# Row maxima transposed once per half into rows 96 to 127 of the queries, and the engines' orders redone

## The chip, the cores and the metric

The kernel runs on all 8 cores of one Trainium2 chip. The 16 sequences of the input are split over the cores, two per core ("batch" 0 and 1 below); the weights are the same on every core. The metric is the device time in microseconds of the slowest core. Within a core five engines run side by side and meet only at semaphores: TensorE (PE, with its weight loads PEld), VectorE (DVE), ScalarE (ACT), GpSimd (POOL) and SyncE (SP), whose queue issues DMA transfers.

## What is computed

```python
x = x + attention(layernorm(x), ctx, ctx, Wc, bc)     # x: 16 x 128 x 256, ctx: 16 x 128 x 64
x = x + ffn(layernorm(x), ...)

# attention: 16 heads of 16, in 4 groups that share keys and values (both are ctx)
scores = einsum('bghsd,bgtd->bghst', qh, kh) / sqrt(16)
out    = einsum('bghst,bgtd->bghsd', softmax(scores), vh) @ Wc.T + bc

# ffn: 128 experts, each a mix of 8 shared bases
probs  = softmax(xt @ w_router);  topk_p, topk_idx = top_k(probs, 4)
basis  = silu(xt @ w_gate) * (xt @ w_up)              # 256 -> 8 x 128
mix    = p / sum(p),  p = amplitudes[..., 0]**2 + amplitudes[..., 1]**2
out    = (sum over the 4 of weight * scale * mix[expert] @ basis) @ w_down
       + (silu(xt @ shared_w_gate) * (xt @ shared_w_up)) @ shared_w_down
```

## The kernel before

All of a core's work is one straight program per engine, in an order written out by hand at the end of each engine's block; semaphores tie the engines together. Nothing loops over data: each batch is one tile of 128 rows by 256 columns.

**Precision.** A float32 number is split into a rounded part and a rest (hi and lo), and products are made as hi·hi + hi·lo + lo·hi. For the queries, the three parts stand side by side in `q_parts`: per head 16 columns hi, 16 lo, 16 hi again, and (before) 16 more of which the first holds the row's maximum. `k_parts` holds hi, hi, lo, and a column of -1 that meets the maximum, so that the product is score minus maximum. `transpose_q` turns four blocks of `q_parts` at a time into a PSUM bank, and `evacuate_qT` copies the bank into `qT`. The weights `w_all` are split in five pieces (0: gate half 0, 1: up half 0, 2: gate half 1, 3: up half 1, 4: the shared expert) by `weight_hi(i)` and `weight_lo(i)`; which engine does a piece is a matter of the written order.

**Attention.** A batch has four units: half h (0, 1) times pair p (0, 1). For unit v, `max_scores` (L705) makes the raw scores with queries as rows, and `maxima` (L1081, DVE) takes their maxima over the keys and writes them into column 48 of each block of `q_parts`. When both units of a half are done, `transpose_q_max` (L719) transposes the same four blocks again, now with the maxima, and `evacuate_q_max` (ACT L490 and L495, DVE L1008 for batch 1's half 1) copies the whole bank into `q_maxT`. `scores` (L734) multiplies it with `kT`, `exps` is the exponential, `values` (L753) the product with the values, `transpose_values`, `reciprocal`, `divide`, `transpose_attn`, `evacuate_attnT` and `project` (L784) follow. `add_bias` (L1073) makes x minus its mean plus the bias, which `seed_y` (L777) puts into the bank that `project` adds to.

**Feed-forward.** `y_full`, `y_hi`, `y_lo` give the split input; `gate`, `up`, `up_quarter` and `shared_in` (all L818) are its products, three matmuls of 512 columns per half of the contraction. For batch 0 `variance2` (L1128), `rsqrt2` on POOL (L381), `copy_logits`, `best_logits`, `exp_logits`, `choose` (L1155), and on PE `transpose_chosen` (L807) and `mix_experts` make the coefficients that `basis` (L1192) needs.

The start of TensorE's program holds 22 products that only keep it busy (`keep_warm`) and two times two more (`bridge`). The DMA queue of SP issues x of batch 0, ctx, Wc, x of batch 1, the bias and then the weights.

Of the kernel before, what the change touches and what calls it, by code (L numbers as in the profile page):

```python
# [29 lines left out]
P = 128  # L30
# [3 lines left out]
DH = 16  # L34
# [10 lines left out]
def build(nc, x, ctx_in, wc, bc, w_router, w_gate, w_up, w_down, amplitudes, expert_scale,  # L45
# [12 lines left out]
    UNITS = PAIRS * HALVES  # L58
    HALF_K = K // 2
# [4 lines left out]
    CONSTS = 4 * B  # L64

    with ExitStack() as stack:
# [12 lines left out]
        def f32(ap):  # L79
            return ap.bitcast(F32)  # L80
# [41 lines left out]
        q_parts = two("q_parts", [P, 2 * PER_GROUP, 2, 4 * DH], F32R)  # L122


        k_parts = two("k_parts", [P, PAIRS, 3, P], F32R)
# [3 lines left out]
        q_maxT = two("q_maxT", [P, PAIRS, PER_GROUP, S], F32R)  # L129
# [65 lines left out]
        ident_step, const_made, k_zeroed = sem("ident_step"), sem("const_made"), sem("k_zeroed")  # L195
# [9 lines left out]
            sem("stats_done"), sem("moments_done"), sem("var_done"), sem("rstd_done"), sem("centered"), sems("xcb_done"))  # L205
        normed_done = sem("normed_done")
        q_hi_done, q_lo_done, q_again_done = sems("q_hi_done"), sems("q_lo_done"), [sems(f"q_again_done{h}") for h in range(HALVES)]
# [50 lines left out]
        def k_place(n, first, count):  # L258

            blocks = k_parts[n][:, :, :, :].rearrange("t p b r -> t (p b r)").rearrange("t (g r) -> t g r", r=P + P // 2)  # L260
            return blocks[:, :, first * DH:(first + count) * DH].rearrange("t g (u d) -> t g u d", d=DH)
# [34 lines left out]
        def _(sp):  # L296
            sp.dma_start(rows[:, 0, :], x[0]).then_inc(x_loaded[0], 16)
            sp.dma_start(ctx_sb[:, :, :], ctx_in.rearrange("b t d -> t b d")).then_inc(ctx_loaded, 16)
            sp.dma_start(wc_sb[:, :, :], wc.rearrange("(m p) d -> p m d", p=P)).then_inc(wc_loaded, 16)
            sp.dma_start(rows[:, 1, :], x[1]).then_inc(x_loaded[1], 16)  # L300
# [18 lines left out]
        def _(pool):  # L319
# [32 lines left out]
            def q_again(h):  # L352
                pool.wait_ge(q_hi_done[1], h + 1)
# [48 lines left out]

            rsqrt(0)
            k_lo(0)
            k_lo(1)
            rsqrt(1)
            copy_values(0)
            q_again(1)
# [4 lines left out]
            weight_lo(1)  # L413
# [3 lines left out]
            split_down_lo()  # L417
            sum_to_four(0)
            split_shared_lo(0)
# [7 lines left out]
        def _(act):  # L427
            def q_hi(n, h):
# [4 lines left out]
                                     scale=rstd[n][:, 0:1]).then_inc(q_hi_done[n], 1)  # L433

            def q_again_second(h):

                act.wait_ge(rstd_done, 2)
                act.wait_ge(centered, 2)
                nc.scalar.activation(q_place(1, h, 2), half_of(xc[1], h), ACT.Copy,
                                     scale=rstd[1][:, 0:1]).then_inc(q_again_done[h][1], 1)  # L440
# [957 lines left out]
```

## Time and profile before

| | |
|---|---|
| time before, median of 3 (range) | 47.44 us (47.25 to 47.66) |
| the profiled execution, its own time | 47.62 us |
| its span on the slowest core, core 0 | 45.5 us |
| spans of the other cores | 44.6 to 45.3 us |
| PE, weight loads beside it | 40.6 us (89%), 32.6 us (72%) |
| DVE, ACT, POOL busy | 35.7 us (78%), 28.0 us (62%), 22.5 us (49%) |
| chain that ended last, by engine | PE 74%, DVE 8%, DMA 6%, issue 3% |

Times in the trace count from the first instruction of the core. "Idle before" is how long an engine stood still ahead of a row, and `<-` names what released it. The time of the execution is 2.1 us above the span; that part does not show in the trace. A row "xN" joins N instructions that follow one another; operations overlap at their ends, so the distance between starts is what one costs its engine, a little less than its length.

### The profile page before, as it was taken

The page shows a single profiled execution, that of the slowest core. Times are in us where ns is not written, and L with a number is a line of the kernel's source. Part 1 is how long each engine was busy: PE and PEld are TensorE (multiplying, and loading weights), DVE is VectorE, ACT ScalarE, POOL GpSimd, SP SyncE. Part 2 cuts the span into 40 slices and gives each one's busy share as a digit, 9 for nine tenths or more (in the row PEclk, how much of TensorE's full clock was granted, in tenths as well). Part 3 has the DMA queues.
Part 4 walks back from the last instruction along what each step waited for, and adds up shares of the span by engine and source line. Part 5 has one row for each costly group of instructions (what it writes and reads, how often), then busy time and mean ns, then how long its engine had stood idle before and what let it go on. Part 6 is the DMA issues. An engine that isn't in the chain of part 4 may idle for free.

```text
span 45.5 us, 977 instructions; the slowest of 8 cores (44.6 to 45.5 us)
## 1 busy us (share of the span) xinstructions
PE 40.6 (89%) x280; PEld 32.6 (72%) x280; DVE 35.7 (78%) x136; ACT 28.0 (62%) x66; POOL 22.5 (49%) x30
## 2 busy tenths in 40 slices
PE   3999379999999988899999999999999999999700
PEld 2777179889949464783878998787887788999300
DVE  1959679999999899598489809999989598996210
ACT  3900657899996995997795555996915800842000
POOL 3201350639399999910001999360073799592000
PEclk9999999999999999999999999999999999999998
DMA  0297378898999988620000000000000000000302
GB/s 0 68 132 249 53 186 147 185 182 198 357 387 320 238 202 264 181 80 7 0 0 0 0 0 0 0 14 0 0 0 0 0 0 0 0 0 0 115 28 87
DMA packets 3876, 4.19 MB, mean 92 GB/s; under 512 B 800, under 2 KB 2848, under 8 KB 3872
## 3 DMA queue, kind: packets, MB, share of 16 engines
q1 hardware_dynamic: 3872, 4.14, 34.8%
q8 instruction: 2, 0.03, 0.3%
q14 instruction: 2, 0.02, 0.2%
HBM read 3.88 MB, written 0.26 MB: 91 GB/s over the span
## 4 chain that ended last, share of the span: by engine, by line
PE 74%; DVE 8%; DMA 6%; issue 3%; ACT 1%; POOL 1%; ACTq 0%
PE bank L818 31%; DMA rows<-in_x 6%; PE bank L705 5%; PE bank L734 4%; PE bank L784 4%; PE bank L753 4%; PE bank L692 4%; PE bank L895 3%; DVE xcb L1073 3%; PE bank L719 2%; PE bank L800 2%; PE bank L900 2%; PE bank L663 2%; PE bank L680 1%; DVE q_maxT L1008 1%
## 5 line engine op out<-in xcount | busy, mean ns | idle before, releaser
L818 PE MATMUL bank<-w_hi,yT_hi 128*128 128x512 f32 (+1 forms) x22 | 9.3, 421 | 0.0
L818 PE MATMUL bank<-w_hi,yT_lo 128*128 128x512 f32 (+1 forms) x22 | 8.3, 376 | 0.0
L818 PE MATMUL bank<-w_lo,yT_hi 128*128 128x512 f32 (+1 forms) x22 | 8.2, 375 | 0.0
L364 POOL TENSOR_TENSOR w_lo<-w_all,w_hi 128x1024 fp32r<-128x1024 f32 x3 | 7.1, 2379 | 0.1
L1081 DVE TENSOR_REDUCE q_parts<-bank 128x4 fp32r<-128x512 f32 x8 | 5.2, 682 | 0.3 <-PE bank L705 0.2
L381 POOL TENSOR_TENSOR rstd<-var,neg_half 128x2 f32<-128x2 f32 x2 | 2.3, 1154 | 6.2 <-DVE var L1128 6.2
L565 ACT ACTIVATE tanh_g<-bank,rstd 128x512 f32<-128x512 f32 x4 | 2.7, 684 | 3.8 <-PE bank L818 3.8
L652 PE MATMUL bank<-const-bfloat16-1.0 128*128 128x256 bf16 x22 | 4.2, 378 | 0.8 <-PEq L1385 0.8
L818 PEld LDWEIGHTS bank<-w_hi,yT_lo 128*128 128x128 f32 x22 | 4.1, 188 | 0.8
L818 PEld LDWEIGHTS bank<-w_hi,yT_hi 128*128 128x128 f32 x22 | 4.2, 189 | 0.8
L1192 DVE SCALAR_TENSOR_TENSOR bases<-bank,coeff,gated 128x128 f32<-128x128 f32 x16 | 4.4, 343 | 0.4
L818 PEld LDWEIGHTS bank<-w_lo,yT_hi 128*128 128x128 f32 x22 | 4.2, 190 | 0.4
L652 PEld LDWEIGHTS bank<-const-bfloat16-1.0 128*128 128x128 bf16 x22 | 2.9, 136 | 1.8 <-issue 0.7
L501 ACT ACTIVATE probs<-bank 128x512 f32<-128x512 f32 x7 | 3.9, 597 | 0.5 <-PE bank L734 0.5
L535 ACT ACTIVATE w_hi<-w_all 128x1024 fp32r<-128x1024 f32 x4 | 4.1, 1056 | 0.0
L734 PE MATMUL bank<-q_maxT,kT 128*128 128x256 f32 x16 | 3.7, 314 | 0.2 <-DVE q_maxT L1008 0.2
L705 PE MATMUL bank<-kT,qT 128*128 128x256 f32 x16 | 3.5, 311 | 0.0
L329 POOL TENSOR_TENSOR rstd<-var_eps,neg_half 128x1 f32<-128x1 f32 x2 | 1.2, 580 | 4.5 <-DVE var_eps L1031 4.5
L734 PEld LDWEIGHTS bank<-q_maxT,kT 128*128 128x128 f32 x16 | 2.4, 188 | 1.3 <-DVE q_maxT L1008 0.5
L692 PE MATMUL bank<-ident_r,q_parts 128*128 128x128 f32 x16 | 2.0, 247 | 1.0 <-ACT q_parts L468 1.0
L1178 DVE SCALAR_TENSOR_TENSOR gated<-tanh_g,bank 128x512 f32<-128x512 f32 x4 | 2.7, 678 | 0.1
L370 POOL TENSOR_TENSOR down_lo<-down_sb,down_hi 128x512 fp32r<-128x512 f32 x1 | 1.3, 1287 | 2.9 <-ACT down_hi L539 2.9
(146 smaller groups left out, 103.4 us busy)
## 6 DMA issues: line engine op xcount, KB each, us to landing
w_all<-in_L_ffn_w_gate SPq DMA_DIRECT2D x2, 512.0 KB, 10.1
w_all<-in_L_ffn_w_up SPq DMA_DIRECT2D x2, 512.0 KB, 11.3
rows<-in_x SPq DMA_DIRECT2D x2, 128.0 KB, 3.5
wc_sb<-in_L_xattn_Wc SPq DMA_DIRECT2D x1, 256.0 KB, 4.4
w_all<-in_L_ffn_shared_w_gate SPq DMA_DIRECT2D x1, 256.0 KB, 9.6
w_all<-in_L_ffn_shared_w_up SPq DMA_DIRECT2D x1, 256.0 KB, 9.9
down_sb<-in_L_ffn_shared_w_down SPq DMA_DIRECT2D x1, 256.0 KB, 7.6
out<-out_sb SPq DMA_DIRECT2D x2, 128.0 KB, 1.7
```

Of the source, the lines that this page charges most:

```text
L364: nc.gpsimd.tensor_tensor(piece(w_lo, i), piece(w_all, i), f32(piece(w_hi, i)), ALU.subtract).then_inc(w_lo_done[i], 1)
L501: nc.scalar.activation(probs[n][v][:, :, :].rearrange("t x s -> t (x s)"), ps_score[v % 2][:, :], ACT.Exp, scale=SCORE_SCALE).then_inc(pro ...
L535: nc.scalar.activation(piece(w_hi, i), piece(w_all, i), ACT.Copy).then_inc(w_hi_done[i], 1)
L565: nc.scalar.activation(tanh_g[half][n][:, :], ffn_bank(n, "gate", half)[:, :], ACT.Tanh, scale=rstd2[n][:, 1:2]).then_inc(tanh_done[n], 1)
L652: nc.tensor.matmul(dst[:, 0:W // 2], ones[:, 0:P], ones[:, 0:W // 2], start=True, stop=True)
L692: t = nc.tensor.transpose(ps_q[h][:, (2 * p + j) * S:(2 * p + j + 1) * S].bitcast(F32R), q_block(n, h, p, j), ident_r[:, :])
L705: t = nc.tensor.matmul(ps_max[p][:, 2 * T * j:2 * T * (j + 1)], qT[n][:, h, 2 * p + j, :], kT[:, n, p, :, :].rearrange("r a t -> r (a t)") ...
L734: t = nc.tensor.matmul(ps_score[p][:, 2 * S * a:2 * S * (a + 1)], kT[:, n, p, a, :], q_maxT[n][:, h, 2 * p:2 * p + 2, :].rearrange("r j s ...
L818: t = nc.tensor.matmul(ffn_bank(n, what, half)[:, 0:width], l[n][:, c, :], r[:, c, col:col + width], start=(c == 0 and i == 0), stop=(c == ...
L1081: nc.vector.tensor_reduce(places[:, p, :, :, 3 * DH], ps_max[p][:, :].rearrange("s (j a t) -> s j a t", a=2, t=T), AX.X, ALU.max).then_inc ...
L1178: nc.vector.scalar_tensor_tensor(out=gated[half][n][:, :], in0=tanh_g[half][n][:, :], scalar=1.0, in1=ffn_bank(n, "gate", half)[:, :], op0 ...
L1192: nc.vector.scalar_tensor_tensor(out=bases[n][:, k, :], in0=src, scalar=coeff[n][:, k:k + 1], in1=gated[half][n][:, i * I:(i + 1) * I], op ...
```

## The change

1. The maxima get a tile of their own, `maxes`, 128 by 128 per half, zero but for columns 96 to 103. `maxima` writes there. `transpose_max` transposes that one block instead of four.
2. `q_parts` shrinks from 64 to 48 columns a head, so `transpose_q` gives 96 rows; `qT` keeps rows 96 to 127 for the maxima, and `q_maxT` is gone. `place_maxima` writes these 32 rows for the four heads of a half at once, the transposed maxima times a 0/1 `mask` that keeps each head's own two rows. `scores` reads `qT`; `max_scores` reads rows 0 to 95 of it.
3. `place_maxima` is one DVE operation (32 partitions by 512) for (batch 0, half 1) and (1, 0), and four ACT operations (32 by 128) for (0, 0) and (1, 1).
4. `mask` is one small reduction on DVE; the columns of -1 in `k_parts` take four small memsets a batch instead of one.
5. ctx is issued from ACT's queue, and SP's queue has x of batch 1 second, ahead of Wc.
6. `bridge` is gone, and the written orders of all engines are new.

```diff
-        q_parts = two("q_parts", [P, 2 * PER_GROUP, 2, 4 * DH], F32R)
+        q_parts = two("q_parts", [P, 2 * PER_GROUP, 2, 3 * DH], F32R)
+        maxes = two("maxes", [P, HALVES, P], F32R)
+        mask = sb("mask", [P, PER_GROUP])
...
-            sp.dma_start(ctx_sb[:, :, :], ctx_in.rearrange("b t d -> t b d")).then_inc(ctx_loaded, 16)
+            sp.dma_start(rows[:, 1, :], x[1]).then_inc(x_loaded[1], 16)
             sp.dma_start(wc_sb[:, :, :], wc.rearrange("(m p) d -> p m d", p=P)).then_inc(wc_loaded, 16)
-            sp.dma_start(rows[:, 1, :], x[1]).then_inc(x_loaded[1], 16)
...
+            nc.scalar.dma_start(ctx_sb[:, :, :], ctx_in.rearrange("b t d -> t b d")).then_inc(ctx_loaded, 16)
...
+            def place_maxima(n, h):
+
+                act.wait_ge(q_max_ps[n], h + 1)
+                act.wait_ge(consts_made, CONSTS + 1)
+                for b in range(PER_GROUP):
+                    t = nc.scalar.activation(qT[n][ROWS:P, h, b, :], ps_qmax[ROWS:P, 0:S], ACT.Copy,
+                                             scale=mask[ROWS:P, b:b + 1])
+                t.then_inc(q_max_done[h][n], 2)
...
-                for p in range(PAIRS):
-                    for j in range(2):
-                        t = nc.tensor.transpose(ps_qmax[:, (2 * p + j) * S:(2 * p + j + 1) * S].bitcast(F32R),
-                                                q_block(n, h, p, j), ident_r[:, :])
-                t.then_inc(q_max_ps[n], 1)
+                nc.tensor.transpose(ps_qmax[:, 0:S].bitcast(F32R), maxes[n][:, h, :], ident_r[:, :]).then_inc(q_max_ps[n], 1)
...
-                                         q_maxT[n][:, h, 2 * p:2 * p + 2, :].rearrange("r j s -> r (j s)"),
+                                         qT[n][:, h, 2 * p:2 * p + 2, :].rearrange("r j s -> r (j s)"),
...
+            def place_maxima(n, h):
+
+                dve.wait_ge(q_max_ps[n], h + 1)
+                dve.wait_ge(consts_made, CONSTS + 1)
+                shape = [P - ROWS, PER_GROUP, S]
+                nc.vector.tensor_tensor(qT[n][ROWS:P, h, :, :], ps_qmax[ROWS:P, 0:S].rearrange("r (u s) -> r u s", u=1).to_broadcast(shape),
+                                        mask[ROWS:P, :].rearrange("r (b u) -> r b u", u=1).to_broadcast(shape),
+                                        ALU.mult).then_inc(q_max_done[h][n], 2)
```

What the orders do is seen at three places. On DVE, from batch 1's first maxima on (`bank3` and `bank4` hold raw scores, `bank0` the transposed maxima), before:

```order
L1013 CAST qT1<-bank2 128x512
L1081 TENSOR_REDUCE q_parts1<-bank3 128x2x2
L1081 TENSOR_REDUCE q_parts1<-bank4 128x2x2
L1242 BN_STATS bias_stats<-bias_bc 128x6
L1004 COPY valuesT0<-bank1 128x256
L1246 BN_AGGR bias_mean<-bias_stats 128x2
L1081 TENSOR_REDUCE q_parts1<-bank3 128x2x2
L1081 TENSOR_REDUCE q_parts1<-bank4 128x2x2
L1073 SCALAR_TENSOR_TENSOR xcb0<-bias_bc,bias_mean,xc0 128x256
```

and now:

```order
L1057 TENSOR_REDUCE maxes1<-bank3 128x4
L1065 TENSOR_TENSOR qT0<-bank0,mask 32x512
L1057 TENSOR_REDUCE maxes1<-bank4 128x4
L1057 TENSOR_REDUCE maxes1<-bank3 128x4
L1227 BN_STATS bias_stats<-bias_bc 128x6
L1065 TENSOR_TENSOR qT1<-bank0,mask 32x512
L1231 BN_AGGR bias_mean<-bias_stats 128x2
L1057 TENSOR_REDUCE maxes1<-bank4 128x4
L1048 SCALAR_TENSOR_TENSOR xcb0<-bias_bc,bias_mean,xc0 128x256
```

The cast of `qT1` and the copy of `valuesT0` went to ACT, and two `place_maxima` stand in their stead. Further down on DVE, from the end of batch 0's attention to the split of its feed-forward input, now (L1071 and L1076 are `reciprocal` and `divide`, L1041 is `weight_lo(1)`, L1099 `y_lo`; before, the cast of `q_maxT1` stood behind the first `divide`, and `weight_lo(2)` where `weight_lo(1)` is):

```order
L1071 RECIPROCAL den_rec0<-bank7 128x8
L1076 TENSOR_TENSOR attn0<-bank7,den_rec0 128x2x4x16
L993 COPY attnT0<-bank1 128x128
L1041 TENSOR_TENSOR w_lo<-w_all,w_hi 128x2x512
L1086 SCALAR_TENSOR_TENSOR attn_w0,attn_mean0<-attn0,wbar 128x256
L1093 TENSOR_SCALAR x1_mean0<-attn_mean0,moments0,bias_mean 128x1
L1099 TENSOR_TENSOR yT_lo0<-yT0,yT_hi0 128x128
L1048 SCALAR_TENSOR_TENSOR xcb1<-bias_bc,bias_mean,xc1 128x256
L1071 RECIPROCAL den_rec1<-bank1 128x8
L1105 BN_STATS stats20<-bank2 128x6
L1099 TENSOR_TENSOR yT_lo0<-yT0,yT_hi0 128x128
```

`weight_lo(1)` and batch 0's mean of the attention now stand ahead of `y_lo(0, 0)`. On POOL (L359 or L360 is `weight_hi`, L364 or L365 `weight_lo`), before:

```order
L359 TENSOR_TENSOR w_hi<-w_all,const-float32-1.0 128x2x512
L364 TENSOR_TENSOR w_lo<-w_all,w_hi 128x2x512
L339 COPY v_ones1<-ctx_sb 128x4x16
L364 TENSOR_TENSOR w_lo<-w_all,w_hi 128x2x512
L381 TENSOR_TENSOR rstd20<-var20,neg_half 128x2
L364 TENSOR_TENSOR w_lo<-w_all,w_hi 128x2x512
```

and now:

```order
L360 TENSOR_TENSOR w_hi<-w_all,const-float32-1.0 128x2x512
L365 TENSOR_TENSOR w_lo<-w_all,w_hi 128x2x512
L340 COPY v_ones1<-ctx_sb 128x4x16
L360 TENSOR_TENSOR w_hi<-w_all,const-float32-1.0 128x2x512
L365 TENSOR_TENSOR w_lo<-w_all,w_hi 128x2x512
L382 TENSOR_TENSOR rstd20<-var20,neg_half 128x2
```

POOL's second `weight_lo` was piece 1, right behind the first split; it is now piece 2, which waits for ACT's `weight_hi(2)`, and POOL makes `weight_hi(1)` ahead of it (ACT did). On PE the first product of the feed-forward is now `up(0, 0, 0)` (it was `gate(0, 1, 0)`), `seed_y(1)` moved from ahead of `values(1, 1)` to behind `gate(0, 0, 0)`, and `transpose_chosen(0)` stands behind `gate(0, 1, 1)`.

## Rows read from the trace of the kernel before

**Rows 1.** Cores: span in us, mean granted TensorE clock.
```profile
core 0: 45.5 us, clock 0.996
```

**Rows 2.** Chain that ended last, in time order: start us, length us, what.
```profile
6.00 0.51 PE bank L692 x4
...
7.18 0.24 PE bank L656 x2
...
9.68 0.41 PE bank L719 x4
...
15.10 0.02 issue
...
18.39 0.50 PE bank L734 x2
...
20.86 0.37 PE bank L777 x2
...
22.39 0.71 PE bank L818 x3
...
31.18 0.11 PE bank L807
...
42.48 0.45 PE bank L900 x2
```

**Rows 3.** Timeline, VectorE: start us, length us, line, operation, count, idle before.
```profile
8.22 1.28 DVE L1081 TENSOR_REDUCE q_parts<-bank 128x4 fp32r<-128x512 f32 x2
...
13.68 0.40 DVE L1004 COPY valuesT<-bank 128x256 f32<-128x256 f32 x1
...
17.46 0.27 DVE L1091 TENSOR_TENSOR attn<-bank,den_rec 128x128 f32<-128x128 f32 x1
17.66 0.67 DVE L1008 CAST q_maxT<-bank 128x512 fp32r<-128x512 f32 x1
...
23.47 0.39 DVE L1101 SCALAR_TENSOR_TENSOR attn_w<-attn,wbar 128x256 f32<-128x256 f32 x1
```

**Rows 4.** Waits: who waited for whom, us in total, times, longest.
```profile
DVE q_parts L1042 <- POOL rstd L329: 0.5, 1, 0.5
...
DVE qT L1061 <- PE bank L692: 0.3, 1, 0.3
```

**Rows 5.** Timeline, GpSimd and VectorE where their operations meet.
```profile
14.46 2.39 POOL L364 TENSOR_TENSOR w_lo<-w_all,w_hi 128x1024 fp32r<-128x1024 f32 x1
...
15.73 1.40 DVE L1073 SCALAR_TENSOR_TENSOR xcb<-bias_bc,bias_mean,xc 128x256 f32<-128x256 f32 x1
...
19.40 0.47 DVE L1073 SCALAR_TENSOR_TENSOR xcb<-bias_bc,bias_mean,xc 128x256 f32<-128x256 f32 x1
...
24.73 1.22 DVE L1066 TENSOR_TENSOR w_lo<-w_all,w_hi 128x1024 fp32r<-128x1024 f32 x1
...
24.89 1.61 POOL L381 TENSOR_TENSOR rstd<-var,neg_half 128x2 f32<-128x2 f32 x1 [5.34 <-DVE var L1128]
...
29.67 0.70 POOL L381 TENSOR_TENSOR rstd<-var,neg_half 128x2 f32<-128x2 f32 x1 [0.82 <-DVE var L1128]
```

**Rows 6.** Timeline, ScalarE copies and splits; GpSimd's first split of weights.
```profile
10.14 0.65 ACT L495 ACTIVATE q_maxT<-bank 128x256 fp32r<-128x256 f32 x2
...
12.49 1.89 POOL L359 TENSOR_TENSOR w_hi<-w_all,const-float32-1.0 128x1024 fp32r<-128x1024 f32 x1 [0.75 <-DMA w_all<-in_L_ffn_w_gate]
...
22.15 2.00 ACT L535 ACTIVATE w_hi<-w_all 128x1024 fp32r<-128x1024 f32 x2
...
24.16 0.28 ACT L516 ACTIVATE attnT<-bank 128x128 f32<-128x128 f32 x1
```

**Rows 7.** Timeline, VectorE: batch 0's second variance and its chosen experts.
```profile
24.60 0.22 DVE L1128 SCALAR_TENSOR_TENSOR var<-var_scale,moments,var_shift 128x3 f32<-128x3 f32 x1
...
29.51 0.28 DVE L1155 SCALAR_TENSOR_TENSOR chosen<-replaced,expo 128x128 f32<-128x128 f32 x1
```

**Rows 8.** DMA queue of SyncE: issue us, length us.
```profile
2.15 0.47 SPq L300 DMA_DIRECT2D rows<-in_x  x1
```

## Prediction: what the change does to the time

> **What bounds the kernel now.** I read the spans first: the slowest core takes 45.5 us at a clock of 0.996 [rows 1], so the clock costs nothing. The chain in order of time comes next, and there the reader should see three stretches [rows 2]. Up to 6.00 us TensorE has nothing to do that counts. From 6.00 to 15.10 it is on the chain without a break, and so it is again from 18.39 until its last product ends at 42.93 (42.48 + 0.45). Between 15.10 and 18.39 it isn't: 3.3 us belong to VectorE. What is taken from TensorE ahead of 15.10 therefore gains nothing by itself; the time of the kernel is set by when attention hands over to the feed-forward (first product at 22.39), plus 20.5 us of TensorE work behind it. I then read the timeline of VectorE over the gap, and that of GpSimd beside it.
>
> The gap has a cause that the two timelines show together [rows 5]. `add_bias(0)` starts at 15.73 and takes 1.40 us; the same operation for batch 1 takes 0.47. GpSimd's `weight_lo(0)` runs from 14.46 to 16.85. If VectorE waits for it, 16.85 - 15.73 = 1.12 us is waiting and 0.28 is work. The mirror case: `rsqrt2(0)` on GpSimd takes 1.61 us beside VectorE's `weight_lo(4)` (24.73 to 25.95), and 0.70 where none runs. So I take it that a VectorE operation with both inputs in SBUF and a GpSimd operation exclude each other for their whole length. The Trainium skill ("SBUF — State Buffer", who interferes with whom) says the same of VectorE operations with two SBUF inputs, and that whichever starts first keeps the shared port to its end; by that rule, the trace agrees.
>
> **TensorE: removed and moved.** Four groups of four transposes become four single ones. The group at 9.68 holds the chain for 0.41 [rows 2]; 12 of 16 transposes at a quarter of that are at most 1.2 us, and 0.9 by groups that cost 0.30. The four bridge products go too, 2 x 0.24 = 0.48. All of it lies ahead of 18.39. `seed_y(1)`, 0.37, moves from ahead of 22.39 to behind the first product. Contracting 96 rows instead of 128 streams the same columns, so I cost it at nothing.
>
> **VectorE up to `add_bias(0)`.** It is the engine that matters there. Gone: the cast of batch 1's query bank (the same shape as the 0.67 one at 17.66), one values copy (0.40), and one `q_hi` (about 0.24). New: `q_again(0)` and one `q_hi` for batch 1 (0.24 each), the mask, and two `place_maxima`. The trace shows no 32-partition operation on 512 columns; it lies between a copy of 256 (0.40) and a maximum over 512 (1.28 for two, 0.60 from start to start) or the cast of 512 (0.67) [rows 3]. I take 0.65, since columns set the length of the rows there. The mask has 8 columns: 0.06 to 0.3, I take 0.15. Added 0.24 + 0.24 + 0.15 + 1.30 = 1.93, removed 1.31: 0.6 more. Against it stands the idle time that batch 1's early statistics can fill: 0.5 for the first rsqrt and 0.3 for the first query transposes [rows 4]. They cancel: the maxima end and `add_bias(0)` is due at 15.5 to 15.9, as before (15.73). The price of filling is that batch 0's first queries are split behind batch 1's statistics, and their transposes start near 6.4 instead of 6.00. x of batch 1 must have landed by 4.5; it is issued near 1.2 instead of 2.15 [rows 8]. Should it be half a microsecond late, that is hidden, as everything ahead of `add_bias(0)` is, by up to the 1.12 us that it then waits for GpSimd. Without that cover each such delay would cost in full.
>
> **ScalarE.** Four copies of 32 by 128 replace one of 512. The nearest row is a copy of 128 x 128 from PSUM, 0.28 [rows 6]: 4 x 0.28 = 1.1 us if nothing overlaps, 0.7 if starts are 0.15 apart, against 0.65 before. For batch 0's half 0 that is up to 0.5 us later for the first scores, again ahead of the waiting `add_bias(0)`. For batch 1's half 1 it replaces VectorE's cast of 0.67, which was the last thing ahead of 18.39; ScalarE has done it by about 17.3.
>
> **The end of the gap.** GpSimd's `weight_lo(0)` depends on the landing of the weights (12.49 - 0.1) [rows 6], so it still ends at 16.85, or up to 0.5 earlier. `add_bias(0)` ends at 17.13. Then reciprocal 0.15, divide 0.27 [rows 3], and both again: 17.95. TensorE transposes and seeds meanwhile, and takes batch 1's unit 2 at 18.15, not at 18.39. Behind 18.39 the old order needed 4.00 us to 22.39; `seed_y(1)` (0.37) and one attention transpose (0.27, now ahead) drop out, and the first pair runs without its fill (0.50 against 0.24). That leaves 3.1 to 3.4, so TensorE is there at 21.25 to 21.5.
>
> VectorE must have the split input ready. GpSimd's `weight_hi(1)` starts near 17.19 and ends at 19.1 (1.89). Then on VectorE: `weight_lo(1)` 1.22, the weighed mean 0.39 [rows 3] + 0.2, `y_lo(0, 0)` 0.25: 21.15. Both meet near 21.3. Bounds: 20.8 if GpSimd's chain is 0.5 earlier, 21.7 if handovers add up.
>
> **Sum.** First product 22.39 -> 21.3 is -1.1; `seed_y(1)` behind it +0.37; the rest of TensorE's work is the same set of products. That is -0.7 on a span of 45.5, and on this execution's own time 47.62 - 0.7 = 46.9. The execution lies 0.18 above the median of the runs, so the forecast in their terms is 46.75.
>
> **The rivals.** *(a) The routing comes late; no change.* Batch 0's second variance ends at 24.8 and its chosen experts at 29.8, 5.0 later [rows 7], and TensorE wants them at 31.18, 8.8 behind its first feed-forward product. In the new order it wants them 8.0 behind, at 29.3. Meanwhile GpSimd's `weight_lo(2)` would run from about 22.2 to 24.6, and square, variance and weighed mean on VectorE (two SBUF inputs each) stand until it ends. The variance is then ready at 24.9 and the chosen experts at 29.9, unless `rsqrt2(0)` is spared its 0.9 of waiting (1.61 - 0.70): 29.0. TensorE stalls 0 to 0.7. With 0.7 the gain is gone: 47.4. For it: VectorE's list there is no shorter than before. Against: the wait for the port need not repeat.
>
> *(b) A wait takes the place of the one removed; slower.* `weight_lo(2)` on GpSimd is released by ScalarE's `weight_hi(2)`, 1.0 us (2.00 for two [rows 6]) behind the copies of batch 1's values. That is 20.7 for the products, 21.2 for the copies, 22.2. VectorE's `y_lo(0, 1)` has both inputs in SBUF and comes behind `y_lo(0, 0)`, `add_bias(1)` 0.3, a reciprocal 0.15 and statistics 0.4: at 22.05. If it is ahead, it costs nothing. If GpSimd gets in first, it stands until 22.2 + 2.38 = 24.6, and with it both divides of batch 1, so that TensorE waits for `transpose_attn(1, 0)` from 23.2 until 25.1: +1.9. Then -0.7 + 1.9 = +1.2: 48.65. The margin is 0.15 us, less than my sum can vouch for; but both sides hang on the same chain, which makes them drift together. By the Trainium skill ("SBUF — State Buffer", who interferes with whom), whichever operation is first has the port to its end, so it is just this race.
>
> *(c) A larger gain.* The weights are issued 0.5 us earlier. If the first piece lands so much earlier, GpSimd's chain, `add_bias(0)`, `weight_lo(1)` and the first product all come 0.5 earlier: 46.25; if the feed-forward also keeps pace, down to 46.0.
>
> *(d) The change doesn't do what it says:* four small copies cost ScalarE as much as one large one, or more, and two `place_maxima` cost VectorE what the casts did. This I already assume; the sum has no gain from it but the place of the last cast.
>
> **Chances.** Forecast 0.42 (46.4 to 47.0), (c) 0.15, (a) 0.25, (b) 0.13, and 0.05 for a front so late that it eats the cover (47.9 and more). What a measurement can tell from no change is 1%, 0.47 us. Faster by over 1% (under 46.97): 0.57; within: 0.26; slower: 0.17. The range 46.1 to 47.9 leaves out the far end of (c), 0.05, and (b) with the late front, about 0.15; the forecast's own range is 46.4 to 47.0.
>
> **What would show it.** `place_maxima` on VectorE at 0.6 to 0.7, four on ScalarE in 0.7 to 1.1; query transposes start near 6.4; `add_bias(0)` again long (over 1 us) beside `weight_lo(0)`, which ends near 16.85; first feed-forward product near 21.3; no break of TensorE's chain behind it. Wrong, if `y_lo(0, 1)` or batch 0's second variance ends within 0.3 us of the end of a `weight_lo` on GpSimd, and TensorE's chain breaks there; or if maxima on VectorE end after 16.9.

## The result: slower by 3%, 49.03 us for a forecast of 46.75

The changed kernel takes 49.03 us (median of 5 runs, 48.86 to 49.28) beside 47.46 us (47.25 to 48.09) for the kernel before on the same chip. The ratio is 1.031, with a 95% interval of 1.026 to 1.035. Times here and below are medians of all executions, while the ratios leave out executions in which one die was slowed by its clock or which lay over 1.5% above the fastest, so the two need not agree to the last digit. The profiled execution took 48.86 us. Its spans and clocks by core:

```profile
core 0: 45.8 us, clock 1.000
core 1: 44.6 us, clock 0.992
core 2: 47.1 us, clock 0.961
...
core 5: 45.6 us, clock 1.000
...
core 7: 46.6 us, clock 0.963
```

Two things differ from [rows 1]. Most cores are longer than they were at a full clock (before, seven of the eight stood between 44.6 and 45.3), and on two cores, one on each die, the mean granted clock has dropped. The page's line of the granted clock, in 40 slices of the slowest core, core 2, says where:

```profile
PEclk9999999999999999755799999999999999999998
```

It fell once, about 19 to 24 us into the span, which is the handover from attention to the feed-forward. The chain that ended last on core 2, over that stretch (start us, length us, what):

```profile
15.26 0.69 DVE maxes L1057
15.95 2.04 DVE xcb L1048
...
18.14 0.30 DVE attn L1076
...
18.49 0.33 PE bank L755
...
19.50 0.73 PE bank L772 x4
...
20.66 0.85 PE bank L772 x4
21.52 1.71 PE bank L741 x16
...
23.81 0.71 PE bank L806 x3
```

The maxima are done at 15.95, as forecast. Then `add_bias(0)` (`xcb`) holds the chain for 2.04 us, where its batch 1 twin takes 0.48, and both divides (`attn`) stand behind it. The first feed-forward product (L806) starts at 23.81; [rows 2] had it at 22.39, and the forecast at 21.3. The timelines of GpSimd and VectorE on that core show what `add_bias(0)` waited for:

```profile
13.30 2.38 POOL L365 TENSOR_TENSOR w_lo<-w_all,w_hi 128x1024 fp32r<-128x1024 f32 x1
15.62 0.24 POOL L340 COPY v_ones<-ctx_sb 128x64 f32<-128x64 f32 x1
15.81 1.90 POOL L360 TENSOR_TENSOR w_hi<-w_all,const-float32-1.0 128x1024 fp32r<-128x1024 f32 x1
```

```profile
15.87 2.12 DVE L1048 SCALAR_TENSOR_TENSOR xcb<-bias_bc,bias_mean,xc 128x256 f32<-128x256 f32 x1
```

It isn't `weight_lo(0)`, which ended at 15.68. It is the operation that the change put behind it: `weight_hi(1)`, moved from ScalarE to GpSimd, started 0.06 us ahead of `add_bias(0)` and ended at 17.71. 17.99 - 17.71 = 0.28 is the work that [rows 5] had left after waiting. Cores 0, 2, 3, 4, 5 and 6 all show this, at 2.12 to 2.17 us, with `weight_hi(1)` 0.01 to 0.06 us ahead each time. Core 1 is an exception that points to the cause. Its weights landed later, its first split started 0.7 us behind core 2's (12.04, 11.33), and so `add_bias(0)` was already standing behind `weight_lo(0)`, and went as soon as that ended. GpSimd's next operation, the copy to `v_ones`, took 0.43 us in its place where it takes 0.24 on core 2, and `weight_hi(1)` came behind it:

```profile
14.01 2.37 POOL L365 TENSOR_TENSOR w_lo<-w_all,w_hi 128x1024 fp32r<-128x1024 f32 x1
16.32 0.43 POOL L340 COPY v_ones<-ctx_sb 128x64 f32<-128x64 f32 x1
16.71 1.89 POOL L360 TENSOR_TENSOR w_hi<-w_all,const-float32-1.0 128x1024 fp32r<-128x1024 f32 x1
```

```profile
15.45 1.21 DVE L1048 SCALAR_TENSOR_TENSOR xcb<-bias_bc,bias_mean,xc 128x256 f32<-128x256 f32 x1
```

So a core that got its data later is the fastest of the eight: first product at 21.12, span 44.6 us. Core 7 shows that later is not better without end. There the first split, waiting for its weights, started 1.6 us behind core 2's, and `add_bias(0)` stood behind `weight_lo(0)` nearly as long as the others behind `weight_hi(1)`:

```profile
14.91 2.35 POOL L365 TENSOR_TENSOR w_lo<-w_all,w_hi 128x1024 fp32r<-128x1024 f32 x1
```

```profile
15.51 2.03 DVE L1048 SCALAR_TENSOR_TENSOR xcb<-bias_bc,bias_mean,xc 128x256 f32<-128x256 f32 x1
```

That is the pair of operations that the forecast had. The two cores that lost their clock in this execution are core 2, held by `weight_hi(1)`, and core 7, held by `weight_lo(0)`.

On TensorE the wait shows as a hole, and then as a slower clock. The timeline of core 2 (the clock is its PEclk column in the windows below it: PE busy, PEld busy, VectorE, ScalarE, GpSimd, PEclk, DMA share, GB/s):

```profile
18.49 0.33 PE L755 MATMUL bank<-ident_f,attn 128*128 128x128 f32 x1 [1.67 <-DVE attn L1076]
```

```profile
15.00:20.00 5.00, 3.11 (x24) 2.44 (x20) 4.87 (x10) 3.38 (x9) 2.71 (x3) 0.95 0.46 140
20.00:25.00 5.00, 5.00 (x35) 3.43 (x34) 2.69 (x11) 3.77 (x10) 0.30 (x1) 0.71 0.00 2
25.00:30.00 5.00, 5.00 (x32) 4.33 (x32) 4.97 (x16) 3.64 (x8) 4.76 (x3) 1.00 0.00 0
```

TensorE was idle for 1.67 us, ran again at full speed for 0.9 us, and then had a stretch at 1.2 GHz, the lower of its two levels: sixteen value products (L741) took 1.71 us where core 6, at full clock, needs 1.00. Core 6 had the same hole (1.67 us) and the same wait at the same time (15.92, 2.12 us) and kept 1.00 throughout; its first product came at 22.50. So 1.3 us of core 2's delay is the clock (23.81 - 22.50), and the rest is the wait.

The part behind the first product did what was forecast. TensorE's chain runs unbroken from 23.81 to 44.53, 20.7 us. The lock that rival (a) spoke of is there too: VectorE's work for batch 0's routing stands behind `weight_lo(2)` (24.70 to 27.10), and the operation that waits is the square of the amplitudes, on 16 elements a partition:

```profile
25.32 1.82 DVE L1202 TENSOR_TENSOR amp_sq<-amp 128x16 f32<-128x16 f32 x1
27.06 0.21 DVE L1113 SCALAR_TENSOR_TENSOR var<-var_scale,moments,var_shift 128x3 f32<-128x3 f32 x1
...
30.74 0.42 DVE L1140 SCALAR_TENSOR_TENSOR chosen<-replaced,expo 128x128 f32<-128x128 f32 x1
```

The chosen experts are ready at 31.16. TensorE takes them at 31.63 and hadn't waited, so that lock cost nothing.

### The profile page after: what moved, and what is told of

Read it like the earlier page. It is cut to its first block, busy times and chain, and to the rows that moved or that the text cites. A ratio compares the mean times of both kernels' runs of the same rounds, so it can differ in the third digit from the quotient of the medians.

```text
span 47.1 us, 965 instructions; the slowest of 8 cores (44.6 to 47.1 us)
## 1 busy us (share of the span) xinstructions
PE 41.3 (88%) x264; PEld 32.9 (70%) x264; DVE 38.3 (81%) x141; ACT 29.2 (62%) x72; POOL 24.0 (51%) x31
## 4 chain that ended last, share of the span: by engine, by line
PE 66%; DVE 13%; DMA 6%; issue 4%; ACT 2%; POOL 2%; DVEq 0%; ACTq 0%
PE bank L806 30%; DMA ctx_sb<-in_ctx 6%; PE bank L772 5%; PE bank L697 4%; DVE xcb L1048 4%; PE bank L722 4%; PE bank L741 4%; DVE maxes L1057 3%; PE bank L883 3%; PE bank L655 2%; PE bank L788 2%; PE bank L888 2%; PE bank L755 2%; DVE q_parts L1023 1%; PE bank L780 1%
## 5 line engine op out<-in xcount | busy, mean ns | idle before, releaser
L365 POOL TENSOR_TENSOR w_lo<-w_all,w_hi 128x1024 fp32r<-128x1024 f32 x3 | 7.7, 2555 | 7.1 <-ACT w_hi L531 7.0
L806 PE MATMUL bank<-w_hi,yT_hi 128*128 128x512 f32 (+1 forms) x22 | 9.1, 413 | 0.0
L806 PE MATMUL bank<-w_hi,yT_lo 128*128 128x512 f32 (+1 forms) x22 | 8.3, 376 | 0.0
L806 PE MATMUL bank<-w_lo,yT_hi 128*128 128x512 f32 (+1 forms) x22 | 8.2, 374 | 0.0
L1057 DVE TENSOR_REDUCE maxes<-bank 128x4 fp32r<-128x512 f32 x8 | 5.2, 686 | 0.2
L806 PEld LDWEIGHTS bank<-w_hi,yT_lo 128*128 128x128 f32 x22 | 4.1, 188 | 0.8
L806 PEld LDWEIGHTS bank<-w_hi,yT_hi 128*128 128x128 f32 x22 | 4.2, 189 | 0.5
L806 PEld LDWEIGHTS bank<-w_lo,yT_hi 128*128 128x128 f32 x22 | 4.2, 191 | 0.5
L697 PE MATMUL bank<-kT,qT 96*128 96x256 f32 x16 | 3.6, 325 | 0.4 <-DVE maxes L1057 0.3
L722 PE MATMUL bank<-qT,kT 128*128 128x256 f32 x16 | 3.8, 337 | 0.0
L360 POOL TENSOR_TENSOR w_hi<-w_all,const-float32-1.0 128x1024 fp32r<-128x1024 f32 x2 | 3.8, 1895 | 0.0
L697 PEld LDWEIGHTS bank<-kT,qT 96*128 96x128 f32 x16 | 2.5, 189 | 1.2 <-issue 0.8
L531 ACT ACTIVATE w_hi<-w_all 128x1024 fp32r<-128x1024 f32 x3 | 3.2, 1055 | 0.0
L722 PEld LDWEIGHTS bank<-qT,kT 128*128 128x128 f32 x16 | 2.6, 206 | 0.6 <-DVE qT L1065 0.4
L741 PE MATMUL bank<-probs,v_ones 128*32 128x256 f32 x32 | 3.1, 493 | 0.0
L772 PE MATMUL bank<-attnT,wcT_c 128*128 128x128 f32 x16 | 3.0, 334 | 0.0
```

Of the source, the lines that this page charges most:

```text
L360: nc.gpsimd.tensor_tensor(piece(w_hi, i), piece(w_all, i), nc.const_aps.tensor(1.0, [P, KC, W], F32), ALU.mult).then_inc(w_hi_done[i], 1)
L365: nc.gpsimd.tensor_tensor(piece(w_lo, i), piece(w_all, i), f32(piece(w_hi, i)), ALU.subtract).then_inc(w_lo_done[i], 1)
L531: nc.scalar.activation(piece(w_hi, i), piece(w_all, i), ACT.Copy).then_inc(w_hi_done[i], 1)
L697: t = nc.tensor.matmul(ps_max[p][:, 2 * T * j:2 * T * (j + 1)], qT[n][0:ROWS, h, 2 * p + j, :], kT[0:ROWS, n, p, :, :].rearrange("r a t -> ...
L722: t = nc.tensor.matmul(ps_score[p][:, 2 * S * a:2 * S * (a + 1)], kT[:, n, p, a, :], qT[n][:, h, 2 * p:2 * p + 2, :].rearrange("r j s -> r ...
L741: t = nc.tensor.matmul(ps_pv[h][VW * g:VW * (g + 1), 0:2 * S], v_ones[n][:, g, :], probs[n][2 * h + p][:, 2 * a:2 * a + 2, :].rearrange("t ...
```

## The experiments

The theory (A): the loss is one race. `weight_hi(1)` on GpSimd beats `add_bias(0)` to something that the two cannot use together, and the clock's fall only follows from the hole. The rivals: (B) the loss lies in the clock, whatever made the hole; (C) the masked maxima, the new DMA order or the new written orders are themselves worse. Each time stands beside that of the kernel before on the same chip. The changed kernel itself was measured on another occasion than the experiments, and was not run again beside them.

**GpSimd lets VectorE go first.**

```diff
+            pool.wait_ge(xcb_done, 1)
             weight_hi(1)
```

> The changed kernel with one wait more: GpSimd starts weight_hi(1) only when add_bias(0) is done. Theory A (the port race): add_bias(0) took 2.12 us on core 2 because weight_hi(1) had started 0.06 us ahead of it; it now takes under 0.7 on every core, TensorE's break ahead of the first attention transpose shrinks by about 1.8 us, no core's clock falls below 0.99, and the time goes from 49.0 to 46.3 to 47.0. Rival B (the loss lies in the masked maxima or in the new front): the time stays above 48.3. Rival C (only the clock matters): add_bias(0) is short but something else makes TensorE idle as long, and the time stays above 48.

46.76 us beside 47.43, ratio 0.991 (0.985 to 0.996). The whole loss is gone, and the kernel is faster than before. GpSimd and VectorE on core 0:

```profile
16.21 1.90 POOL L360 TENSOR_TENSOR w_hi<-w_all,const-float32-1.0 128x1024 fp32r<-128x1024 f32 x1 [0.57 <-DVE xcb L1049]
```

```profile
15.65 0.48 DVE L1049 SCALAR_TENSOR_TENSOR xcb<-bias_bc,bias_mean,xc 128x256 f32<-128x256 f32 x1
```

GpSimd gives up 0.57 us, VectorE gains 1.64 (2.12 - 0.48), and the first product comes at 20.76. The clock is kept on all cores of the profiled execution, though not in every other one (table below). The expectation of under 0.7 us on every core did not hold: on cores 2 and 7, where the first weights landed late, `add_bias(0)` still waits for `weight_lo(0)` and takes 1.76 and 2.23 us, as the forecast had it for the slowest core; they end last, at 45.1 and 45.4 us. One line, one wait, 2.27 us: (C) falls as the cause of the loss.

The same kernel measured once more, for the size of the gain:

> The changed kernel with weight_hi(1) of GpSimd waiting for add_bias(0), the same as before, measured in more rounds: is it faster than the kernel before, or only as fast? The account by the port says 46.5 to 47.0 and a ratio of 0.985 to 0.995; if the first measurement was a lucky one, 47.0 to 47.4 and a ratio whose interval holds 1.

46.75 beside 47.26 us, ratio 0.989 (0.981 to 0.996). It beats both kernels: by 1.1% the one before, and by 4.6% in medians the changed one, which ran on another occasion (46.75 to 49.03).

**TensorE kept busy in the hole**, the race left as it is. Twelve products of constants, whose result nobody reads, stand where it would idle.

```diff
             transpose_values(0, 1)
+            keep_warm(12, bank[3])
             transpose_attn(0, 0)
```

> The changed kernel with 12 bf16 products of 256 columns more on TensorE (about 1.3 us at the full clock), between transpose_values(0, 1) and transpose_attn(0, 0), where it stood idle for 1.67 us. add_bias(0) still takes about 2.1 us. Theory A with the clock as its second part: the granted clock stays at 1.00 on all cores, the cores that took 47.1 take about 45.8, and the time goes from 49.0 to 47.5 to 47.9. Rival (the clock fell for another reason than the idle stretch): clock 0.96 on two or three cores as before and 48.8 to 49.2.

47.66 beside 47.43 us, ratio 1.009 (1.005 to 1.014). The clock is 1.000 on all cores, while six of them still show `add_bias(0)` at 2.11 to 2.13. This divides the loss: 49.03 - 47.66 = 1.37 us is clock, and 47.66 - 46.76 = 0.90 is the wait itself. By the ratios (1.031, 1.009, 0.991), which allow for the two occasions, it is 1.0 and 0.9 us. The wait counts for less than the 1.64 us that it costs a single core, because the slowest core of the kernel with GpSimd's wait is one with late weights, whose first product comes at 22.11 anyway. (B) is right on half of the time or more and wrong on the root, since without the wait there is no hole to fill. Cores 5 and 7 of this run show the race won by VectorE:

```profile
15.92 2.08 POOL L360 TENSOR_TENSOR w_hi<-w_all,const-float32-1.0 128x1024 fp32r<-128x1024 f32 x1
```

```profile
15.71 0.54 DVE L1049 SCALAR_TENSOR_TENSOR xcb<-bias_bc,bias_mean,xc 128x256 f32<-128x256 f32 x1
```

Being 0.21 us ahead instead of 0.06 behind makes 0.54 out of 2.12, and it costs GpSimd 0.19. These two cores also show what the filler costs where there is no hole for it. On core 7 `add_bias(0)` ends at 16.25, as on core 3 of the kernel with GpSimd's wait, and the first product comes at 21.71 instead of 20.85:

```profile
16.66 1.34 PE bank L648 x12
...
21.71 0.70 PE bank L806 x3
```

**The wait and the filler together.** The filler stands one place earlier than before, ahead of `transpose_values(0, 1)`, and not behind it as the expectation says.

```diff
+            pool.wait_ge(xcb_done, 1)
             weight_hi(1)
...
             scores(1, 1)
+            keep_warm(12, bank[3])
             transpose_values(0, 1)
             transpose_attn(0, 0)
```

> The changed kernel with both edits: GpSimd's weight_hi(1) waits until add_bias(0) is done, and twelve products of zeros fill TensorE's gap behind the values' transposes. If the port was the cause and the clock only followed from the stall, removing the port wait has already removed the fall, and the twelve products add nothing: 46.6 to 46.9, granted clock 1.0, first feed-forward product within 0.15 us of that with the wait alone (20.6 to 21.1 on cores whose weights landed in time). If some executions with the wait alone still lost clock (on cores where weight_lo(0) is late), the median falls by 0.1 to 0.4 us and the slow executions go. If the twelve products are themselves in the way of the transposes behind them, 46.9 to 47.2.

47.57 beside 47.26 us, ratio 1.008 (1.004 to 1.012), outside every outcome that was written down. The chain on core 3 shows why:

```profile
16.59 1.36 PE bank L649 x12
17.95 0.23 PE bank L750 x2
...
18.45 0.30 DVE attn L1078
...
18.80 0.33 PE bank L756
...
22.32 0.70 PE bank L807 x3
```

The products need 1.36 us, and with the wait gone there is no hole of that length: they delay the transposes of the values behind them, and through these the second divide. The first product comes at 22.32 instead of 20.85 on that core. I had estimated 0.15. The place isn't the reason: with the wait alone, core 3's transposes of the values start at 16.33 and its first attention transpose at 16.74, so that there is no room behind them either, and cores 5 and 7 of the filler's own run paid 0.8 to 0.9 us with it in that place. The filler was free beside the wait that covered it, and without it the kernel is 0.8 us slower (47.57 to 46.75).

**The order of the two, by the written order.** `add_bias(0)` one place earlier, ahead of `maxima(1, 3)`:

```diff
-            maxima(1, 3)
             add_bias(0)
+            maxima(1, 3)
```

> The changed kernel with add_bias(0) one place earlier, ahead of maxima(1, 3), where it meets weight_lo(0) and not the start of weight_hi(1). Theory A (who starts first has the port): on cores where weight_lo(0) ends near 15.7, add_bias(0) is already waiting, is next, and takes 0.8 to 1.1 us; weight_hi(1) then waits for it. maxima(1, 3) and the divides come about 1 us earlier than in the changed kernel: 47.0 to 47.8. Rival (GpSimd wins every time): add_bias(0) takes about 2.7 us and the time stays at 49 or more.

On all eight cores `add_bias(0)`, started at 15.06 to 15.49, stands behind `weight_lo(0)` and not behind `weight_hi(1)`, and takes 0.69 to 1.10 us, near the 0.8 to 1.1 that the theory expects. The ratio is 1.005 (0.999 to 1.012), no difference from before that can be told: the maxima behind it are later by the wait, since they stand in the same queue, and TensorE has a hole of 0.93 to 1.35 us on every core. (The median, 48.37 beside 47.30 and over the 47.0 to 47.8 expected, is of executions half of which had a core with a fallen clock; see the table below.)

And behind the first copy of the attention, with TensorE's `seed_y(0)` moved to match:

```diff
-            add_bias(0)
             reciprocal(0, 0)
...
             evacuate_attnT(0, 0)
+            add_bias(0)
```

> The changed kernel without any added wait; add_bias(0) moves behind both divides and evacuate_attnT(0, 0) on VectorE, and seed_y(0) behind scores(1, 2) on TensorE. Theory A: add_bias(0) may still meet weight_hi(1) or weight_lo(0) and wait up to 0.8 us, but nothing that attention needs stands behind it, so the divides come at 16.1 to 16.9 on all cores, also on those where the weights land late. First feed-forward product at 20.8 to 21.3, clock 1.00, time 46.2 to 46.8. Rival D (what counts is GpSimd's port use as such, in whatever place): above 48.

Here it starts at 16.96 to 17.69 and takes 0.48 to 0.51 on five cores, 0.64 to 1.40 on three; ratio 1.001 (0.995 to 1.007), the first product at 20.90 to 21.95. The divides no longer stand behind anything of GpSimd, and the span of the slowest core is 45.2. The gain of GpSimd's wait isn't there, for a reason that the edit brought along: on core 1 the chain holds 0.44 us of `seed_y(0)` ahead of the projection, where it was off the chain on core 0 with GpSimd's wait. The median, 47.83 beside 47.30 where 46.2 to 46.8 was expected, again holds executions with a fallen clock, four of ten.

**The moved operation back on its engine**: `weight_hi(1)` on ScalarE behind `evacuate_values(0, 1)`.

```diff
 POOL
-            weight_hi(1)
             weight_lo(2)
 ACT
             evacuate_values(0, 1)
+            weight_hi(1)
```

> The changed kernel with one part undone: weight_hi(1) back on ScalarE, behind the copies of batch 0's values; GpSimd goes from copy_values(1) to weight_lo(2). Theory A: nothing gets ahead of add_bias(0) (0.5 us, or up to 1.2 where the weights land late), ScalarE's place_maxima(1, 1) comes 1.0 us later and VectorE's weight_lo(1) no longer waits for GpSimd: 46.5 to 47.3. Rival B (the loss lies elsewhere in the new orders): above 48.

47.33 beside 47.30 us, ratio 1.003 (0.997 to 1.009). `add_bias(0)` takes 0.47 to 0.51 on all cores. This undoes the race and nothing else, and the loss is gone; but the gain isn't there either, since ScalarE is then late with the last masked maxima. On core 4 the chain goes through them:

```profile
17.25 1.13 ACT qT L443 x4
...
18.42 0.50 PE bank L722 x2
...
21.89 0.70 PE bank L806 x3
```

So moving `weight_hi(1)` to GpSimd was worth having (ratio 1.003 on ScalarE, 0.991 on GpSimd with the wait); only its place in the race was not.

**The masked maxima alone**, in the kernel before: its orders, its bridge and its DMA stay.

```diff
-            evacuate_q_max_first(0)
-            evacuate_q_max_first(1)
+            place_maxima(0, 0)
...
-            evacuate_q_max(0, 1)
+            place_maxima(0, 1)
```

> The kernel before in its own orders, with its bridge and its DMA order, and only the maxima changed: own tile, one transpose per half, 96-row queries, mask, place_maxima wherever evacuate_q_max stood (three times on ScalarE, once on VectorE). Theory A: no GpSimd operation gets ahead of add_bias(0), so no slowdown: 47.0 to 47.5 (the transposes saved lie ahead of VectorE's stretch; four ScalarE copies take 1.1 us where one took 0.6). Rival B (the masked maxima cost the time): above 48.

48.02 beside 47.43 us, ratio 1.012 (0.998 to 1.026), over the 47.0 to 47.5 expected, but unclear. On cores that kept their clock the median span is 45.7 us, against 44.6 for the kernel before. In the profiled execution one core had lost clock, from about 11.7 us on, far ahead of the handover. The first products come at 22.4 to 22.8 on the seven others, where [rows 2] had 22.39 on the slowest and core 2 had 21.35. On ScalarE, core 2 of this kernel, and then core 2 of the kernel before:

```profile
13.00 1.12 ACT L494 ACTIVATE qT<-bank,mask 32x128 fp32r<-32x128 f32 x4
```

```profile
12.06 0.60 ACT L490 ACTIVATE q_maxT<-bank 128x512 fp32r<-128x512 f32 x1
```

Four copies of 32 by 128 take 1.12 us, 0.28 from one start to the next, which is the length of one of 128 by 128 [rows 6]; the one large copy took 0.60. Half a microsecond, three times, on ScalarE: in the old orders the new maxima bring nothing, and by the spans they cost about 1 us. That it is the new orders that make use of what TensorE saves is the likely reading, and no run takes the orders apart to show it.

**The old DMA order**, with e1's wait kept in the changed kernel:

```diff
-            sp.dma_start(rows[:, 1, :], x[1])
+            sp.dma_start(ctx_sb[:, :, :], ctx_in.rearrange("b t d -> t b d"))
             sp.dma_start(wc_sb[:, :, :], ...)
+            sp.dma_start(rows[:, 1, :], x[1])
...
-            nc.scalar.dma_start(ctx_sb[:, :, :], ctx_in.rearrange("b t d -> t b d"))
```

> e1_pool_waits with the DMA order of before: ctx second on SyncE's queue, x of batch 1 behind Wc, nothing on ScalarE's queue. If the earlier landing of x of batch 1 carries the front, its statistics hold up q_hi(0, 0) on VectorE until it lands near 6.4, and the front is 1.5 to 2 us later, of which nothing is hidden since GpSimd no longer holds the port: 48.0 to 48.8. If the DMA order is only tidying: 46.6 to 46.9.

50.06 beside 47.43 us, ratio 1.062 (1.052 to 1.073), over the 48.0 to 48.8 that I had written. VectorE waits 2.9 us for batch 1's rows, and TensorE stands in front of the query transposes, behind them in VectorE's queue:

```profile
DVE stats L998 <- DMA rows<-in_x: 2.9, 1, 2.9
...
PE bank L684 <- issue: 2.5, 1, 2.5
```

```profile
PEclk9999999965589999999999999999999999999997
```

The sum had the delay and not the clock: it fell right after this hole, on all eight cores (0.929 to 0.964) and in all four executions. The new orders don't work with the old DMA order. Whether the new DMA order would have helped the old orders was not run.

**Can the kernel before be helped by the same wait?** `weight_lo(0)` behind `add_bias(0)`, since [rows 5] showed it there as the one that was waited for.

```diff
-            weight_lo(0)
             copy_values(1)
+            pool.wait_ge(xcb_done[0], 1)
+            weight_lo(0)
             weight_lo(1)
```

> The kernel before, with copy_values(1) ahead of weight_lo(0) on GpSimd and weight_lo(0) waiting for add_bias(0). Theory A: add_bias(0) takes about 0.3 us on all cores (0.6 to 1.4 before), attention ends 0.3 to 1.1 earlier, and the time falls from 47.45 to 46.7 to 47.1, unless the later weight_lo(0) makes TensorE wait. Rival: the break there is ended by other work (the maxima's copy), and the time stays within 0.2 of 47.45.

48.43 beside 47.43 us, ratio 1.025 (1.017 to 1.033): slower, where 46.7 to 47.1 was expected. On core 6 `add_bias(0)` is short (0.48), and then:

```profile
16.08 4.97 POOL L364 TENSOR_TENSOR w_lo<-w_all,w_hi 128x1024 fp32r<-128x1024 f32 x2 [2.50 <-DVE xcb L1074]
```

```profile
18.75 3.39 DVE L1067 TENSOR_TENSOR w_lo<-w_all,w_hi 128x1024 fp32r<-128x1024 f32 x1
22.07 0.21 DVE L1001 CAST yT_hi<-yT 128x128 fp32r<-128x128 f32 x1
```

GpSimd's two `weight_lo` ran to 21.05 back to back, and VectorE's own `weight_lo(2)`, due at 18.75, stood until then: 3.39 us for 1.22 of work, with the split of the feed-forward's input behind it and a hole of 1.32 us on TensorE. The wait hadn't gone, it had moved to the next place where the two engines meet.

**How often the clock falls.** Every execution lists each core's mean granted clock. A core that loses it for one stretch shows 0.96 or so, against 0.99 to 1.00 otherwise, so the cores under 0.98 can be counted over all executions:

```
kernel                         executions   with a fall   cores   median span, clock kept / fallen
before (beside the experiments)        60             2   2/480   44.6  / 47.2
changed                                 5             5   13/40   45.5  / 47.1 us
with GpSimd's wait (both runs)         16             3   5/128   44.3  / 46.5
with the filler                        10             1    1/80   45.4  / 47.3
with both                              12             0    0/96   45.6  / -
bias behind the first copy             10             4    4/80   44.8  / 46.7
bias first                             10             5    8/80   45.0  / 47.2
weight_hi(1) on ScalarE                10             1    1/80   45.0  / 46.5
masked maxima alone                     5             2    2/40   45.7  / 47.2
wait in the kernel before               4             0    0/32   45.9  / -
with GpSimd's wait, old DMA             4             4   32/32   -     / 47.9
```

A fall goes with 1.5 to 2.6 us more of span (the last column's differences). In the changed kernel it comes on a third of the cores, and the time is that of the slowest of eight: all five executions had one. The wait brings it down to 4 in 100 cores, the filler to 1 in 80. That is how 1.37 us of the median go with the filler although six cores of the profiled execution had never lost their clock.

The holes ahead of the first product, in the profiled executions, go with this only roughly. The changed kernel has 1.59 to 1.72 us on seven of its eight cores; bias first has 0.93 to 1.35 on all eight; GpSimd's wait has 1.31 and 1.78 on the two late cores of its first run; the runs with the filler have at most 0.34. But the wait in the kernel before has 1.31 to 1.33 on all eight cores and not one fall in 32.

## Why the prediction was wrong, step by step

**The step that failed** is the first of "The end of the gap": "GpSimd's `weight_lo(0)` depends on the landing of the weights (12.49 - 0.1) [rows 6], so it still ends at 16.85, or up to 0.5 earlier. `add_bias(0)` ends at 17.13." It had two faults. One is a size: `weight_lo(0)` ended at 15.68 on core 2 and between 15.38 and 15.93 on six cores. The 16.85 of [rows 5] belonged to the core of the kernel before whose weights had landed last, since I had read the slowest core alone; in that run `add_bias` took only 0.61 to 0.64 on six of the others. I allowed 0.5 us of this and counted it as pure gain (rival (c)). The other fault is the one that cost the time: once `weight_lo(0)` is out of the way, the next GpSimd operation is a candidate for the same exclusion, and I had written that operation's start (17.19) from the same late end. With the real end it starts at 15.81, and `add_bias(0)` was due, by my own sum, at 15.5 to 15.9. On core 7, whose weights landed last, the step held in kind: `weight_lo(0)` ended at 17.26 and `add_bias(0)` at 17.54. The rule that I used, that the two exclude each other for their whole length, held in every run; I applied it to one pair of operations instead of to all that GpSimd does near the moment.

**Rival (b)** had the right mechanism, GpSimd in first and the divides behind it, and put it on `weight_lo(2)` against `y_lo(0, 1)`. There VectorE won by 0.43 us (24.27 against 24.70). It happened one handover earlier, with `weight_hi(1)`. Its price was near (49.03 beside 48.65), but it was made up otherwise: +1.9 for the wait was forecast, while measured were 0.90 for the wait and 1.0 to 1.37 for the clock. That the price came near is luck. "The clock costs nothing" was read from [rows 1] for the kernel before, and I didn't ask what a hole of 1.7 us would do to it.

**The other steps of the forecast:**
- The maxima end and `add_bias(0)` is due at 15.5 to 15.9: 15.87 on core 2, 15.45 to 16.12 on all.
- `place_maxima` on VectorE 0.65: 0.70. On ScalarE 0.7 to 1.1: 1.12, just past the far end. The masked maxima's own run has the same 1.12, three times.
- Query transposes near 6.4: 6.14 on core 2, and batch 1's rows had landed when VectorE wanted them (its statistics start at 4.25 without a wait).
- First product near 21.3: 23.81 on the slowest core. With the race decided for VectorE, 20.64 to 21.07 on the six cores whose weights came in time, and 21.80 and 22.11 on the two others. The median then measured, 46.76, is the forecast's 46.75, but by luck and not by its way: the cores of the forecast's case (late weights) are later than it said, and the others earlier.
- Behind the first product 20.9 us without a break: 20.7.
- Rival (a), routing late: the lock came (1.82 for `amp_sq`), the stall did not.

**What stays open.** Equal holes did not end equally. Core 6 of the changed kernel had the same hole as core 2 and kept its clock, and core 7 of the kernel with the wait kept it behind 1.78 us. Over many executions the hole makes the fall likely (13 of 40 cores, against 5 of 128 where GpSimd waits and 1 of 176 in the two runs with filler); what decides it in the single case, these runs don't tell. The 13 were counted on another occasion than the rest, and only two of them were seen in a trace, one of which would have had its hole from `weight_lo(0)` with or without the race. Nor is it shown what makes it fall in 8 of 80 cores where `add_bias(0)` comes first: the profiled execution has holes of 0.93 to 1.35 us on all eight cores and kept its clock on all. A fall can come without a long hole: core 7 of the masked maxima's own run lost its clock behind an idle stretch of 0.64 us that core 0 had too (0.62) and kept it. No run varied the hole's length by itself.

## What to carry to other kernels

When a long GpSimd operation is moved, list every VectorE operation with two SBUF inputs that is due within its length, and ask for each which of the two will be first; where the margin is less than the spread of the DMA landings, write the order down with a wait on the engine that has time to spare (here 0.57 us of GpSimd's for 1.64 of VectorE's). Then look where the delayed operation ends: in the kernel before, the same wait only moved the collision (1.22 to 3.39 us). Read such margins on all cores, not on the slowest: the slowest core of one run can be the exception in the next. And price a hole in TensorE's work twice, once for its length and once for the clock behind it.

## What the runs showed of the hardware

- A VectorE operation waits as long whatever its own size: one on 16 elements a partition took 1.82 us where it takes 0.17 in the kernel before, one on 1024 waited 3.39 - 1.22 = 2.17, and one on 256 waited 1.64. The Trainium skill ("SBUF — State Buffer", who interferes with whom) says that whichever starts first keeps the shared port; the traces agree, with 0.06 us deciding over 1.64.
- The one that stands waiting goes ahead of the other engine's next operation: on core 1 `add_bias(0)` waited from 15.45, `weight_lo(0)` ended at 16.38, and `add_bias(0)` was done at 16.66, 0.28 us later. It was GpSimd's copy that gave way (0.43 us for 0.24). The same 0.3 us or so lies between the two ends on core 7, on the late cores of the kernel with GpSimd's wait, and on all eight cores where `add_bias(0)` comes first, and the copy took 0.43 or 0.44 on each of those eight. So here a VectorE operation that came early paid for the rest of one GpSimd operation (up to 1.75 us with the latest weights), and one that came 0.06 us late for a whole one. This is why late weights made the fastest core.
- A copy on ScalarE got no shorter with fewer partitions: those of 32 by 128 (scaled by the mask) are 0.35 us long on average and follow one another every 0.28, and the unscaled one of 128 by 128 is 0.28 long.
- The granted clock fell on 13 of 40 cores in the kernel whose TensorE has a hole of about 1.67 us on most cores, and on 32 of 32 where the old DMA order makes one of 1.6 to 2.5 us. In the changed kernel it was a matter of single cores: neighbours kept theirs in the same execution.
